# Moving the value projections of the context to the end of each phase and from ScalarE to VectorE

## Chip, cores and metric

The kernel runs on one core of a Trainium2 chip. The metric is the device time of one launch in microseconds; three runs of the kernel before gave a median of 672.33 us (671.04 to 673.13). The engines are named as in the profile: PE is TensorE's matmul, PEld its weight load, DVE is VectorE, ACT ScalarE, POOL GpSimd, SP the queue that starts most transfers.

## The reference

Two layers of gated cross attention run over x (4 batches of 256 tokens, 128 channels) with a context of 1601 tokens of 64 channels per batch. Every layer is an attention and a mixture of experts, each behind a layer norm and added with a tanh gate. Cut to its core:

```python
x = x + tanh(g_xattn[0]) * L0_xattn(layernorm(x), ctx)   # causal self attention + cross attention, 16 heads of 8
x = x + tanh(g_ffn[0])   * L0_ffn(layernorm(x))          # 8 experts, silu(gate) * up, grouped top 2
x = x + tanh(g_xattn[1]) * L1_xattn(layernorm(x), ctx, ctx)
x = x + tanh(g_ffn[1])   * L1_ffn(layernorm(x))          # 8 experts, exact gelu, top 2, a shared expert
# in each cross attention
k = ctx @ Wk + bk ;  v = ctx @ Wv + bv                   # 1601 x 128
y = softmax(q k^T / sqrt(8)) v                           # per head
```

## The kernel before

**Phases and units.** One phase is the attention of one batch in one layer. There are eight, in the order of two lanes: phases 0, 1 are layer 0 of batches 0, 1; 2, 3 are layer 1 of the same; 4 to 7 the same for batches 2 and 3. A phase of layer 0 has 60 units (8 of self attention, 52 of cross attention), one of layer 1 has 52. Two units make a cycle: TensorE computes the scores of four heads times two for one tile of 128 keys (`score_cycle`), ScalarE takes the exponential of three banks (1536 columns, the even unit) and of a fourth (512 columns, the odd one), and one cycle later TensorE multiplies them with the values (`value_cycle`). Scores of a cycle wait for the large exponential of the cycle before.

**Side steps.** Everything else is cut into steps that stand between the units: for phase F+1 the context turned (`ctxT`), keys (`keys`), values (`values`), layer norm (`ln_attn`), turned input (`xT_attn`), queries (`qk_self`, `q_cross`), and the splits of keys and queries into high and low parts; for phase F-1, whose attention is finished, its output (`yT`, `project`), norm, router and experts. All engines go through one list of steps in one order (`phase_slots`); each does its part of a step. TensorE's part of a step stands behind the scores (even unit) or behind the values matmuls (odd unit) of its cycle, and its queue is worked off in order, as are VectorE's and ScalarE's.

**The order** is written by hand: `FIRST` and `FIRST_REST` (prologue, for phase 0), `SECOND` (phase 0), `MIDDLE` (phases 1, 2, 5, 6: the experts of layer 0 are in it), `RESTART` (phases 3, 4: layer 1's feed-forward with a gelu, and the next batch's context), `FINISH` and `AT_END`. `side_slots` spreads a list over the units of its phase by weights: most steps weigh 10, a wait 4, a layer norm part 5, and `key_split`, `softmax` and `gelu` nothing. The last 7 units (`TAIL`) get no steps.

**Banks.** The results of side steps go through two banks, `spare`, in strict turn (`SPARE_PLACE`, numbered in the order of the list). A step on TensorE waits until the step two before it has been read (`spare_take`), and the reader waits until it is filled (`spare_wait`).

**Values.** `values` 0 to 3 project 4, 4, 4 and 1 tiles of 128 context tokens with 16 small matmuls per full bank (line 1421 through `columns`); ScalarE copies each bank into `v_cross` (line 806), leaving every ninth column, which holds ones. The first value cycle of the next phase's cross attention waits for the reads of the last two.

**The safe shift.** `key_split` 0 to 3 are VectorE's: the maximum and minimum of all keys (lines 931, 933), from them the bounds (`key_bounds`), the high part (941) and the low part (943), whose transfer into the score operands follows. `bound` multiplies those bounds with the signs of the queries on TensorE, `count` counts the heads whose bound is small, and `shift` reads the count into a register on TensorE and VectorE and branches. The step `gelu` does the routing of layer 1 on VectorE (`route1`, ends at line 1063), and on ScalarE the gelu between two table loads. `gateT` and `gated` bring its gates to the experts (lines 1558, 1272, 1565).

Of the kernel before, what the change touches and what calls it, by code (L numbers as in the profile page):

```python
# [11 lines left out]
ACT = mybir.ActivationFunctionType  # L12
# [3 lines left out]
B, T, C = 4, 256, 128  # L16
TT = T // P
S, CC = 1601, 64
H, D = 16, 8
# [123 lines left out]
def blend(*lists):  # L143

    at = [((k + 0.5) / len(steps), n, step) for n, steps in enumerate(lists) for k, step in enumerate(steps)]
    return [step for _, _, step in sorted(at, key=lambda v: v[0:2])]
# [17 lines left out]
def shift_steps(a, filler):  # L164

    return [("bound", a)] + filler[0:1] + [("count", 0)] + filler[1:3] + [("shift", 0)] + filler[3:]
# [8 lines left out]

SECOND = (blend([("turn", n) for n in range(TURNS)], LN_ATTN + CTX) + [("xT_attn", 0), ("qk_self", 0)]
          + blend(SELF_SPLIT, KEYS) + [("v_self", 0), ("q_cross", 0), ("bound", SELF)]
          + blend(VALUES + 3 * WAIT, KEY_SPLIT) + shift_steps(CROSS, 3 * WAIT))

MIDDLE = (KEYS[0:2] + WAIT + KEYS[2:3] + 2 * WAIT + [("yT", 0)] + WAIT + [("project", 0)] + LN_FFN[0:1] + KEYS[3:]  # L180
          + LN_FFN[1:2] + VALUES[0:1] + LN_FFN[2:] + [("xT_ffn", 0), ("router0", 0)] + experts0() + LN_ATTN[0:1] + VALUES[1:2]
          + LN_ATTN[1:2] + VALUES[2:3] + LN_ATTN[2:] + [("xT_attn", 0), ("q_cross", 0)] + VALUES[3:] + WAIT
          + shift_steps(CROSS, 3 * WAIT))

HIDDEN1 = [("xT_ffn", 0), ("hidden", 0), ("hidden", 1), ("hidden", 2), ("gelu", 0)]
EXPERTS1 = [("gated", 0), ("gated", 1), ("expert1", 0), ("expert1", 1)]
RESTART = (blend(CTX, LN_ATTN) + [("xT_attn", 0), ("qk_self", 0)] + blend(SELF_SPLIT, KEYS[0:3])
           + [("q_cross", 0), ("yT", 0)] + KEYS[3:] + [("project", 0), ("v_self", 0)] + LN_FFN + [("bound", SELF)]
           + HIDDEN1 + blend(VALUES + WAIT, KEY_SPLIT) + [("gateT", 0)] + shift_steps(CROSS, EXPERTS1))
FINISH = (8 * WAIT + [("yT", 0), ("project", 0)] + LN_FFN + WAIT + HIDDEN1 + 2 * WAIT + [("gateT", 0)] + EXPERTS1)  # L190
AT_END = ([("yT", 0), ("project", 0)] + LN_FFN + [("xT_ffn", 0), ("hidden", 2), ("gelu", 0), ("hidden", 0), ("hidden", 1),
          ("gateT", 0)] + EXPERTS1)
# [17 lines left out]
def side_slots(F):  # L210

    n = UNITS_OF[F]
    slots = [[] for _ in range(n)]
    first, steps = 0, side_steps(F)
    if F == 0:
        first = SELF_UNITS - 1
        for i, step in enumerate(FIRST_REST):
            slots[i * first // len(FIRST_REST)].append((PROLOGUE, step))
    total = sum(WEIGHT.get(kind, FULL) for kind, _ in steps)
    room = n - first - (TAIL if F < PHASES - 1 else 0)  # L220
    at = 0
    for step in steps:
        slots[first + min(at * room // total, room - 1)].append((F, step))
        at += WEIGHT.get(step[0], FULL)
    return slots


# [32 lines left out]
def flamingo(nc, x, ctx_512, g_xattn, g_ffn, Wk, bk, Wq, bq, Wv, bv, Wck, bck, Wcq, bcq, Wcv, bcv, Wp, bp,  # L260
             gate_w, w13, w2, W1q, b1q, W1k, b1k, W1v, b1v, W1o, b1o,
             gate1, Wf1, bf1, Wf2, bf2, Ws1, bs1, Ws2, bs2, route_scale, out):
    with ExitStack() as ctx:
# [476 lines left out]
        def _(act):  # L740
# [17 lines left out]
            def side(F, step):  # L758
# [29 lines left out]
                elif kind == "keys":  # L788
                    if i == 0:
                        wait_positive(act, k_split[CROSS], F + 1)  # L790
                        if F == PROLOGUE:
# [3 lines left out]
                    ps = spare_wait(act, use)  # L795
                    spare_free(act.activation(kf[:, c0:c1], ps[:, 0:c1 - c0], ACT.Identity,  # L796
                                              bias=qk_b[:, bias:bias + 1]), use)
                elif kind == "values":
                    if i == 0:
                        wait_positive(act, probs_used, FIRST_UNIT[max(F, 0)] // 2)  # L800
                        if F == 0:
                            spare_read(act, (F, "turn", TURNS - 1))
                    tiles = value_tiles(i)
                    k0, n, rows = tiles[0][0], len(tiles), tiles[0][1]
                    ps = spare_wait(act, use)
                    spare_free(act.activation(v_cross[lane][0:rows, k0:k0 + n, :, 0:D],  # L806
                                              ps[0:rows, 0:n * C].rearrange("p (t h d) -> p t h d", t=n, h=H),
                                              ACT.Copy), use)
                elif kind == "v_self":
                    wait_positive(act, probs_used, self_units_before(F) // 2)  # L810
                    ps = spare_wait(act, use)
# [42 lines left out]
        def _(dve):  # L854
# [268 lines left out]
            def side(F, name, groups):  # L1123
# [79 lines left out]
                        signs(CROSS)  # L1203
                elif kind == "key_split":
                    key_split(F, i)
                elif kind == "bound":
                    bound(use, i)
                    if i == SELF and F != PROLOGUE:
# [410 lines left out]
```

## Time and profile before

| | |
|---|---|
| median of three runs | 672.33 us (671.04 to 673.13) |
| profiled execution, its own time | 673.36 us |
| its span, first to last instruction | 671.3 us |
| granted TensorE clock, mean | 0.953 of full |
| busy: TensorE, ScalarE, VectorE | 556.1, 505.1, 338.2 us |
| exponentials (line 756) | 448, 432.4 us busy |
| value projections on TensorE | 31.1 us busy |

The span is what the views show; 2.1 us of the execution's own time lie around it. A row of a view gives a start in us from the span's start, a duration in us, the engine, the line of the kernel, the operation, and the tiles written and read; in brackets stands how long the engine was idle before it and what ended that.

### The profile page before, as it was taken

Reading aid. Unit: us, or ns where it says so; the run is one execution under the profiler, and the core shown is the slowest. Engines: PE = TensorE matmul, PEld = TensorE weight load, DVE = VectorE, ACT = ScalarE, POOL = GpSimd, SP = SyncE. Lnnn points to the kernel's source line nnn. Section 1 sums busy time; section 2 is a strip of 40 time slices with the busy share of each in tenths; the row PEclk is TensorE's granted clock in tenths of the full one; section 3 lists DMA queues with packets and bytes.
Section 4 is the critical chain, followed back from the end, with each engine's and each line's share of the span. In section 5 each row is a group of like instructions: output and inputs, shape, how many; then the busy total and the mean of one; then the engine's idle time right before and its main releaser. Section 6 shows DMA issues by size and latency. Waiting matters only on the chain. (4 is left out here: it accounts for less than half of the span.)

```text
span 671.3 us, 24053 instructions
## 1 busy us (share of the span) xinstructions
PE 556.1 (83%) x10635; PEld 314.9 (47%) x10635; DVE 338.2 (50%) x1034; ACT 505.1 (75%) x613; POOL 11.6 (2%) x32
## 2 busy tenths in 40 slices
PE   3669898899979998697978878889988999787746
PEld 2456553555535563344544445455544565333423
DVE  6561372585536754457435572276543775223143
ACT  2359998777798678698776897877789777899732
POOL 3000000000000000000000000000000000000000
PEclk9599998999999999899988989999999999999787
DMA  5374124003020041120401104000410031100000
GB/s 166 106 260 120 33 87 152 2 3 141 11 67 2 3 150 36 25 88 2 154 18 56 33 2 154 9 3 2 149 35 3 3 112 40 36 2 1 2 9 12
DMA packets 30191, 38.43 MB, mean 57 GB/s; under 512 B 10408, under 2 KB 26374, under 8 KB 30086
## 3 DMA queue, kind: packets, MB, share of 16 engines
q1 hardware_dynamic: 29510, 35.30, 16.0%
q8 instruction: 85, 1.39, 0.9%
q0 software_dynamic: 576, 1.57, 0.7%
q14 instruction: 20, 0.16, 0.1%
HBM read 6.77 MB, written 0.52 MB: 11 GB/s over the span
## 5 line engine op out<-in xcount | busy, mean ns | idle before, releaser
L756 ACT ACTIVATE probs<-score_ps 128x1536 f32<-128x1536 f32 (+1 forms) x448 | 432.4, 1011 | 95.4 <-PE score_ps L1324 80.9
L1357 PE MATMUL acc<-probs,vo 128*9 128x256 f32 (+1 forms) x3328 | 223.3, 386 | 17.7 <-ACT probs L756 10.1
L1324 PE MATMUL score_ps<-qo,ko 32*128 32x256 f32 (+1 forms) x1664 | 106.3, 329 | 37.4 <-ACT probs L756 32.8
L1357 PEld LDWEIGHTS acc<-probs,vo 128*9 128x9 f32 (+1 forms) x3328 | 81.5, 91 | 94.9 <-ACT probs L756 17.9
L1324 PEld LDWEIGHTS score_ps<-qo,ko 32*128 32x128 f32 (+1 forms) x1664 | 62.4, 182 | 111.2 <-ACT probs L756 84.2
L1421 PE MATMUL spare<-xT,w13T 128*32 128x256 f32 x1024 | 68.0, 383 | 4.6 <-DVE y L1111 2.3
L1029 DVE STREAM_TRANSPOSE turned<-acc 128x512 f32<-128x512 f32 x24 | 17.2, 717 | 63.4 <-PE acc L1357 63.2
L1421 PEld LDWEIGHTS spare<-xT,w13T 128*32 128x32 f32 x1024 | 28.8, 109 | 27.4 <-DVE hidT L1236 4.8
L1236 DVE SCALAR_TENSOR_TENSOR hidT<-qp_self,spare 128x512 f32<-128x512 f32 x32 | 22.0, 688 | 25.0 <-ACT qp_self L823 23.8
L1421 PE MATMUL spare<-w2T,hidT 128*32 128x128 f32 x1024 | 34.2, 274 | 0.2
L1242 DVE SCALAR_TENSOR_TENSOR hidT<-hidT,spare 128x512 f32<-128x512 f32 x32 | 22.0, 687 | 22.8 <-PE spare L1421 22.3
L1421 PE MATMUL spare<-w_cv,cxT 128*32 128x128 f32 (+1 forms) x816 | 31.1, 291 | 0.0
L1421 PEld LDWEIGHTS spare<-w2T,hidT 128*32 128x32 f32 x1024 | 27.6, 110 | 6.9 <-DVE hidT L1242 2.2
L1183 DVE TENSOR_TENSOR cxT<-spare,cxT 64x512 fp32r<-64x512 f32 (+2 forms) x20 | 9.8, 489 | 41.3 <-ACT cxT L786 40.6
L823 ACT ACTIVATE qp_self<-spare 128x512 f32<-128x512 f32 x32 | 19.0, 595 | 12.6 <-PE spare L1421 12.6
L796 ACT ACTIVATE kf<-spare,qk_b 128x512 f32<-128x512 f32 (+1 forms) x32 | 19.0, 598 | 11.6 <-PE spare L1509 11.5
L1421 PEld LDWEIGHTS spare<-w_cv,cxT 128*32 128x32 f32 (+1 forms) x816 | 24.7, 117 | 5.2 <-issue 0.5
L1509 PE MATMUL spare<-cxT,w_ck 128*128 128x512 f32 (+1 forms) x64 | 21.8, 430 | 2.6 <-DVE w_ck L1142 2.0
L1421 PE MATMUL spare<-ident,xn 128*32 128x128 f32 x256 | 11.7, 307 | 10.6 <-DVE xn L901 10.6
L1113 DVE SCALAR_TENSOR_TENSOR y<-spare,combine,y 128x128 f32<-128x128 f32 x56 | 17.0, 346 | 6.5 <-PE spare L1421 6.5
L806 ACT ACTIVATE vo<-spare 128x512 f32<-128x512 f32 (+1 forms) x32 | 16.7, 521 | 3.3 <-PE spare L1421 2.9
L1357 PE MATMUL acc<-probs,vo_self 128*9 128x256 f32 (+1 forms) x256 | 15.0, 357 | 2.2 <-DVE turned L1029 2.2
(191 smaller groups left out, 523.4 us busy)
## 6 DMA issues: line engine op xcount, KB each, us to landing
ko<-kp_cross SPq DMA_DIRECT2D x26, 800.5 KB, 5.8
raw<-in_L_ffn_w_weight SPq DMA_DIRECT2D x12, 256.0 KB, 3.3
qo<-qp_cross SPq DMA_DIRECT2D x24, 128.0 KB, 2.3
cx<-in_ctx SPq DMA_DIRECT2D x4, 384.0 KB
qo_self<-qp_self SPq DMA_DIRECT2D x12, 128.0 KB, 2.1
ko_self<-kp_self POOLq DMA_DIRECT2D x12, 128.0 KB, 2.5
qo<-zeros SPq DMA_DIRECT2D x8, 128.0 KB, 3.0
xs<-in_x SPq DMA_DIRECT2D x4, 128.0 KB, 2.6
```

The costliest lines, as they stand in the source:

```text
L756: act.activation(dst, src, ACT.Exp, scale=SCALE).then_inc(probs_ready, 1)
L796: spare_free(act.activation(kf[:, c0:c1], ps[:, 0:c1 - c0], ACT.Identity, bias=qk_b[:, bias:bias + 1]), use)
L806: spare_free(act.activation(v_cross[lane][0:rows, k0:k0 + n, :, 0:D], ps[0:rows, 0:n * C].rearrange("p (t h d) -> p t h d", t=n, h=H), ACT ...
L823: act.activation(gate_tanh, ps[:], ACT.Tanh, scale=0.5).then_inc(tanh_ready, 1)
L1029: dve.transpose(turned[:].rearrange("p n b w -> p (n b w)"), acc[:]).then_inc(acc_read, 1)
L1113: ins = dve.scalar_tensor_tensor(ffn[lane][:, t, :], src, combine[:, t, e:e + 1], ffn[lane][:, t, :], ALU.mult, ALU.add)
L1236: spare_free(dve.scalar_tensor_tensor(hidT[:, i % 2, :, :].rearrange("p c t -> p (c t)"), gate_tanh, 1.0, ps[:], ALU.add, ALU.mult), use)
L1242: spare_free(dve.scalar_tensor_tensor(hid, hid, 0.5, ps[:], ALU.mult, ALU.mult), use)
L1324: mm = pe.matmul(score_ps[0:keys, at:at + nq], k_op[rows, PAIR * g + n, kt * P:kt * P + keys], q_op[rows, PAIR * g + n, q0:T], start=(n == ...
L1357: mm = pe.matmul(acc[32 * i:32 * i + D + 1, T * n + q0:T * n + T], v_op[0:keys, kt, h, :], probs[0:keys, k % PROBS, at:at + nq], start=(kt ...
L1421: mm = pe.matmul(out[c:d], w[:, c:d], x, start=start, stop=stop, skip_group_check=True)
L1509: mm = pe.matmul(ps[:, 0:c1 - c0], ck_w[layer_of(F + 1)][:, n, :], cxT[lane][:, c0:c1], start=(n == 0), stop=(n == 1))
```

## The change

The four `values` steps leave their places in `SECOND`, `MIDDLE` and `RESTART` and go to the end of each list, which puts them last in the order of the two banks, behind `shift`. `side_slots` no longer spreads them by weight, but sets them 7, 6, 4 and 2 units before the end of the phase. In the lists waits stand in for some of them, so that the weights of the other steps sum to less and each list is spread anew: in phase 0 by 40 less, in the middle phases by 24, in phases 3 and 4 by 36. The copy out of the bank becomes a `tensor_copy` on VectorE, in the prologue's four steps as well, which keep their places.

```diff
 SECOND = (blend([("turn", n) for n in range(TURNS)], LN_ATTN + CTX) + [("xT_attn", 0), ("qk_self", 0)]
           + blend(SELF_SPLIT, KEYS) + [("v_self", 0), ("q_cross", 0), ("bound", SELF)]
-          + blend(VALUES + 3 * WAIT, KEY_SPLIT) + shift_steps(CROSS, 3 * WAIT))
+          + blend(3 * WAIT, KEY_SPLIT) + shift_steps(CROSS, 3 * WAIT) + VALUES)
...
-          + LN_FFN[1:2] + VALUES[0:1] + LN_FFN[2:] + [("xT_ffn", 0), ("router0", 0)] + experts0() + LN_ATTN[0:1] + VALUES[1:2]
-          + LN_ATTN[1:2] + VALUES[2:3] + LN_ATTN[2:] + [("xT_attn", 0), ("q_cross", 0)] + VALUES[3:] + WAIT
-          + shift_steps(CROSS, 3 * WAIT))
+          + LN_FFN[1:2] + WAIT + LN_FFN[2:] + [("xT_ffn", 0), ("router0", 0)] + experts0() + LN_ATTN[0:1] + WAIT
+          + LN_ATTN[1:2] + WAIT + LN_ATTN[2:] + [("xT_attn", 0), ("q_cross", 0)] + 2 * WAIT
+          + shift_steps(CROSS, 3 * WAIT) + VALUES)
...
-           + HIDDEN1 + blend(VALUES + WAIT, KEY_SPLIT) + [("gateT", 0)] + shift_steps(CROSS, EXPERTS1))
+           + HIDDEN1 + blend(2 * WAIT, KEY_SPLIT) + [("gateT", 0)] + shift_steps(CROSS, EXPERTS1) + VALUES)
...
-    first, steps = 0, side_steps(F)
+    first, steps = 0, [step for step in side_steps(F) if step[0] != "values"]
...
+    for at, step in zip((0, 1, 3, 5), VALUES if F < PHASES - 1 else ()):
+        slots[n - TAIL + at].append((F, step))
     return slots
...
-                    ps = spare_wait(act, use)
-                    spare_free(act.activation(v_cross[lane][0:rows, k0:k0 + n, :, 0:D],
-                                              ps[0:rows, 0:n * C].rearrange("p (t h d) -> p t h d", t=n, h=H),
-                                              ACT.Copy), use)
...
+                    ps = spare_wait(dve, use)
+                    spare_free(dve.tensor_copy(v_cross[lane][0:rows, k0:k0 + n, :, 0:D],
+                                               ps[0:rows, 0:n * C].rearrange("p (t h d) -> p t h d", t=n, h=H)), use)
```

The units of the steps that the text below speaks of, before and after, worked out from the lists and weights:

| phase | step | before | after |
|---|---|---|---|
| 0 | self bound, key splits 0 to 3, cross bound, count, shift | 41, 43, 46, 48, 49, 49, 51, 52 | 46, 47, 47, 48, 49, 49, 50, 52 |
| 1, 5 | last expert, turned input, cross query, bound, count, shift | 41, 47, 47, 50, 51, 52 | 43, 47, 48, 49, 51, 52 |
| 2, 6 | last expert, turned input, cross query, bound, count, shift | 35, 39, 40, 42, 43, 44 | 36, 40, 40, 42, 43, 44 |
| 3 | gelu, key splits 0 to 3, gates turned, cross bound, first gated step, shift | 28, 30, 31, 33, 35, 35, 36, 37, 42 | 33, 33, 33, 33, 34, 34, 35, 36, 42 |
| 4 | gelu, key splits 0 to 3, gates turned, cross bound, first gated step, shift | 33, 35, 37, 39, 41, 42, 43, 44, 50 | 38, 38, 39, 39, 40, 40, 41, 42, 50 |
| 4 | first context turn | 0 | 1 |
| 0 | values 0 to 3 | 42, 43, 45, 46 | 53, 54, 56, 58 |
| 1, 5 | values 0 to 3 | 9, 43, 45, 48 | 53, 54, 56, 58 |
| 2, 6 | values 0 to 3 | 7, 36, 38, 41 | 45, 46, 48, 50 |
| 3 | values 0 to 3 | 28, 30, 31, 33 | 45, 46, 48, 50 |
| 4 | values 0 to 3 | 33, 35, 37, 39 | 53, 54, 56, 58 |

## Rows read from the trace of the kernel before

**Rows 1.** The page: busy us of each engine, share of the span, instructions.

```profile
PE 556.1 (83%) x10635; PEld 314.9 (47%) x10635; DVE 338.2 (50%) x1034; ACT 505.1 (75%) x613; POOL 11.6 (2%) x32
```

**Rows 2.** Waits: who waited for whom, us in total, times, longest.

```profile
ACT probs L756 <- PE score_ps L1324: 80.9, 95, 4.6
...
PE spare L1421 <- DVE xn L901: 10.6, 9, 4.5
...
PE acc L1357 <- ACT vo L806: 1.1, 2, 0.5
```

**Rows 3.** The copies of the values, and VectorE's nearest operation on a bank.

```profile
L806 ACT ACTIVATE vo<-spare x32: 265/599/629, 33.1 to 570.2; 128x512 f32<-128x512 f32 x24, 65x128 f32<-65x128 f32 x8
...
L1236 DVE SCALAR_TENSOR_TENSOR hidT<-qp_self,spare 128x512 f32<-128x512 f32 x32 | 22.0, 688 | 25.0 <-ACT qp_self L823 23.8
```

**Rows 4.** Windows: length, busy us of PE, PEld, DVE, ACT, POOL, granted clock, DMA.

```profile
190.75:192.81 2.06, 1.49 (x28) 0.60 (x25) 0.00 (x0) 1.94 (x2) 0.00 (x0) 1.00 0.06 20
48.19:104.82 56.63, 52.80 (x1108) 33.15 (x1102) 24.08 (x68) 52.83 (x70) 1.63 (x3) 0.97 0.26 79
270.23:309.64 39.41, 31.83 (x542) 16.56 (x544) 21.39 (x76) 30.92 (x38) 1.63 (x3) 0.96 0.16 49
...
395.70:399.80 4.10, 3.98 (x56) 2.45 (x56) 3.82 (x10) 2.80 (x4) 0.00 (x0) 0.58 0.01 4
```

**Rows 5.** The chain that ended last, in phase 6's experts: start, us, what.

```profile
551.44 0.86 PE acc L1357 x16
552.30 0.87 PE spare L1421 x32
553.17 0.44 PE score_ps L1324 x7
```

**Rows 6.** Timeline of phase 2, from its last expert to the shift.

```profile
249.35 1.08 PE L1421 MATMUL spare<-w2T,hidT 128*32 128x128 f32 x32
...
253.11 1.08 PE L1421 MATMUL spare<-w_cv,cxT 128*32 128x128 f32 x32
...
255.57 0.64 PE L1421 MATMUL spare<-ident,xn 128*32 128x128 f32 x16 [0.52 <-DVE xn L901]
...
256.83 0.64 PE L1421 MATMUL spare<-xT,w_q 128*32 128x256 f32 x8 [0.18 <-DVE xT L1169]
...
262.50 1.05 PE L1357 MATMUL acc<-probs,vo 128*9 128x256 f32 x16 [0.97 <-issue]
```

**Rows 7.** Timeline of phase 0, from the self bound to the count.

```profile
92.31 0.28 PE L1528 MATMUL spare<-q_sign,bounds 128*48 128x256 f32 x1
...
94.77 1.82 DVE L931 TENSOR_REDUCE k_range<-kf 128x1 f32<-128x1601 f32 x1 [0.57 <-DVE q_sign L962]
...
99.36 0.23 DVE L923 TENSOR_SCALAR bounds<-head_of,k_range 128x16 fp32r<-128x16 f32 x1
...
103.72 0.23 PE L1532 MATMUL spare<-ones,safe 16*1 16x1 f32 x4
```

**Rows 8.** Timeline of phase 3, behind the gelu.

```profile
313.78 0.57 ACT L806 ACTIVATE vo<-spare 128x512 f32<-128x512 f32 x1
314.18 0.18 DVE L1063 TENSOR_TENSOR combine<-e_rank,red_r 128x16 f32<-128x16 f32 x1
...
322.37 0.42 DVE L1272 COPY xn<-spare 9x256 f32<-9x256 f32 x1 [0.16 <-PE spare L1558]
...
324.20 1.06 PE L1565 MATMUL spare<-ident,combine 128*32 128x128 f32 x32
```

**Rows 9.** Timeline of phase 4's first cycles.

```profile
345.45 1.41 DVE L1183 TENSOR_TENSOR cxT<-spare,cxT 64x512 fp32r<-64x512 f32 x2 [6.96 <-ACT cxT L786]
...
347.70 1.14 PE L1357 MATMUL acc<-probs,vo_self 128*9 128x256 f32 x16 [2.20 <-DVE turned L1029]
```

**Rows 10.** Timeline of the prologue: the keys' low part, and the scores behind their transfer.

```profile
36.60 1.83 DVE L943 TENSOR_TENSOR kp_cross<-kf,kp_cross 128x1601 fp32r<-128x1601 f32 x1 [0.22 <-DVE bounds L923]
...
47.65 0.51 PE L1324 MATMUL score_ps<-qo,ko 32*128 32x256 f32 x8 [3.32 <-DMA ko<-kp_cross]
```

More of the change, by code:

```diff
@@ L797, in side @@
                                               bias=qk_b[:, bias:bias + 1]), use)
[L798 to L804, printed above, removed]
-                    ps = spare_wait(act, use)
-                    spare_free(act.activation(v_cross[lane][0:rows, k0:k0 + n, :, 0:D],
-                                              ps[0:rows, 0:n * C].rearrange("p (t h d) -> p t h d", t=n, h=H),
-                                              ACT.Copy), use)
                 elif kind == "v_self":
@@ L1205, in side @@
                     key_split(F, i)
+                elif kind == "values":
+                    if i == 0:
+                        wait_positive(dve, probs_used, FIRST_UNIT[max(F, 0)] // 2)
+                        if F == 0:
+                            spare_read(dve, (F, "turn", TURNS - 1))
+                    tiles = value_tiles(i)
+                    k0, n, rows = tiles[0][0], len(tiles), tiles[0][1]
+                    ps = spare_wait(dve, use)
+                    spare_free(dve.tensor_copy(v_cross[lane][0:rows, k0:k0 + n, :, 0:D],
+                                               ps[0:rows, 0:n * C].rearrange("p (t h d) -> p t h d", t=n, h=H)), use)
                 elif kind == "bound":
```

## The prediction

> **What bounds the kernel now.** The page's busy shares come first: TensorE 83%, ScalarE 75%, VectorE 50% [rows 1]. No engine is full, so the bound has to be found stretch by stretch. The waits say where ScalarE's idle time comes from: 95 waits of its exponentials for TensorE's score matmuls, 80.9 us [rows 2]. The exponentials are the clock of the kernel: one cycle (two units) needs a 1536-column and a 512-column one.
>
> The stretches have three kinds of cycle, and the reader should see each. In a quiet one (the first of [rows 4], one cycle in phase 1's last units) ScalarE is busy 1.94 of 2.06 us and TensorE 1.49. I take 2.05 us as the floor of a cycle. TensorE has about 0.55 us free in it. In a crowded one the chain runs on TensorE alone [rows 5]: values 0.86, a side step 0.87 (1.0 with its start), scores 0.44. So a cycle with one full side step is 0.44 + 0.86 + 1.0 = 2.30 us (0.25 over the floor), and with two 3.30 (1.25 over). In the third kind TensorE stands at the head of its queue for VectorE: the layer norm [rows 6], the key split [rows 7], the routing [rows 8]. TensorE's steps run in written order, so nothing passes such a wait. That third kind decides here.
>
> **The reads themselves.** 32 reads leave ScalarE: 24 of 599 ns and eight short ones of 265, together 16.7 us. The nearest VectorE row is 688 ns for 512 columns out of a bank [rows 3]; the copy has one operand less but a strided target. Bounds: 0.6 and 0.75 us; I take 0.69, some 18 us in all. In the tails VectorE has no work, so there it is hidden. In the prologue it is not (below).
>
> **Tail, seven phases.** The projections were in the middle; now they stand 7, 6, 4 and 2 units before the end, in quiet cycles. Three full ones cost 0.25 each; the fourth has one tile (0.4 us) and fits. But in phases 0, 1, 2, 5 and 6 the first is in the cycle of the shift, where TensorE already loses 0.97 us reading the flag (the last of [rows 6]); nothing is free there, so it costs its whole 1.0. Tail: +1.5 in those five, +0.75 in phases 3 and 4.
>
> **Middle phases 1, 2, 5, 6.** Here the four projections were cheap, as they ran while TensorE would wait for a layer norm. In phase 2 the last expert starts at 249.35, two projections follow (the second at 253.11), and at 255.57 TensorE still waits 0.52 us for the norm [rows 6]. The norm is a chain on VectorE, 5.1 us from the expert's end (250.43) whatever TensorE does. With the projections gone the expert moves back one unit and its turn still needs the same chain: the turn slips by about 1.2 us, and the cross query behind it (which waits another 0.6 for the copy, 256.83) takes the bound and count along by 0.3. So +1.5 in phases 2 and 6; with the tail +3.0 each. In phases 1 and 5 the steps move closer: the count and bound come at units 51 and 49 behind a query at 48 that was at 47; I find +1.65 at the turn and +1.55 at the bound, where about 1.3 was paid before, for turn and query in one slot (the 0.52 and 0.6 of phase 2 are the same waits): +1.9. One crowded step fewer in sixteen cycles gives back 0.95. With the tail, +2.5 each. The four phases: +11.0. Bounds: +4 (the norm's cover costs nothing, tail only, less the 0.95 twice) and +14.
>
> **Phase 0.** Forty weight units of values are gone from the schedule, so the steps ahead of the self bound spread out, and those behind it close up. The stretch of 22 cycles before the shift took 56.63 us [rows 4], 11.5 over the floor. Spread out, the part to the bound's unit 46 is 18 cycles; counted by kind (first cycle 1.35 as now, seven single turns 1.75, context and turn 2.0, keys four times 0.35, the rest 1.0) it is 7.5 over: -4.0. Behind it lies the chain. From the self bound on TensorE (92.31) to the count (103.72) VectorE does the bound, the signs, two reductions of the keys, their bounds, copy and subtraction: 11.4 us, working without a gap from 94.77 on [rows 7]. Five cycles lay between; now it is units 46 to 50, two cycles, 4.1 us. TensorE stops first at the cross bound (which needs the bounds after 99.36), then at the count: 11.4 - 4.1, about +7.4. The tail adds 1.5, less the 1.0 that a low clock cost at this shift before: +0.5. Phase 0: +3.9.
>
> **Phases 3 and 4.** The same happens behind the gelu. Between the routing's last operation (314.18) and VectorE's copy of the turned gates (322.37) lies the whole key split, 8.2 us [rows 8]; the gated step (324.20) needs that bank. Before, the split was spread over some seven units, with the projections between. Now gelu, split and gates stand in two units. ScalarE resumes 0.8 us behind the routing without the projection's 0.57 us, and the gated step's place comes 2.6 us later: it would wait for 8.7 us and is due at 3.4. That is +5.2 in phase 3 and, with one more unit between, +4.7 in phase 4.
> What they gain: in phase 3 the 14 cycles to the gelu took 39.41 us, 10.7 over the floor [rows 4]; spread over 16 they are 7.6 over (the self turn no longer holds a score back, 1.5; bound, turn and hidden step no longer share units, 1.5): -3.1. The reads in the gelu stall and the crowded projections: -1.1. Tail +0.75. Phase 3: +1.75.
> In phase 4 the context's steps move behind VectorE's output of the last group. Before, the context's subtraction (1.41 us) stood ahead of the transpose, and TensorE waited 2.20 us for it [rows 9]. That wait goes, and the steps behind follow: -4.0 (bounds -2.2, the wait alone, and -4.5). The spreading gives -1.5, half of phase 3's, the projections, two of them in the slow stretch behind the gelu (the last of [rows 4]), -2.3. With +4.7 and the tail: -2.4.
>
> **Prologue.** VectorE now copies two banks (1.38 us) inside the key split that ends with the subtraction at 36.60; the keys' transfer starts after it, and TensorE waits 3.32 us for its landing at 47.65 [rows 10]. Up to +1.4; other loads share the nine us from the subtraction's end (38.43) to the landing, so +0.8.
>
> **Sum:** 0.8 + 3.9 + 5.0 + 6.0 + 1.75 - 2.4 = +15.0 us. The span of 671.3 becomes 686.3, and with the 2.1 us around it (673.36 - 671.3) 688.4. The profiled execution is 1.0 above the median shown (672.33): 687.3, forecast 687.
>
> **Clock.** Behind the stop at phase 4's gelu the granted clock was 0.58 of full over 4.1 us, and the value matmuls ran at half rate (the last of [rows 4]). That is 1.2 GHz for most of it; it cost some 1.8 us (4.10 against 2.30 for a cycle with one step). Whether the new stops bring such falls the rows don't tell; the sum holds none, rival 3 does.
> The Trainium skill ("TensorE: Matmul & The Clock Gate", "What's actually happening") calls the throttled clock the default that activity releases; by that rule each of the three new stops brings a fall, and the time is 692; the row of phase 4 agrees with it.
>
> **Rivals.**
> 1. *Faster.* The bound is ScalarE plus crowded cycles; the steps leave both. Each full projection taken from a crowded cycle saves 0.87 to 1.0. If 18 of the 21 lay in such cycles and the split's chain found cover, -16 - 2 and the tail +9.0 make -9: 663. It decides if TensorE's waits at the cross bound in phase 0 and the gated steps in phases 3 and 4 stay under 1 us. For it: 16.7 us less on ScalarE. Against it: TensorE waited for that read 1.1 us in all [rows 2], and the chains of [rows 6 to 8]. Chance 0.14.
> The Trainium skill ("Perfetto Trace Analysis", "Identifying the Most-Contended Engine") would relieve the engine with the highest occupancy; of ScalarE and VectorE that is ScalarE, and by that rule moving 16.7 us off it is a gain of up to that much, 656. The trace's 80.9 us of ScalarE waiting for scores speaks against it.
> 2. *No change.* Phase 4's gain repeats at other phase starts, another 4 us each in phases 0 and 3, and the middle phases cost only their tail: 672. Chance 0.06.
> 3. *Slower still.* Two falls of the clock at each of the three long stops in phases 0, 3 and 4, 1.8 us each: +11, 698; with one each, +5.4: 692. Chance 0.20 for 690 or more.
> 4. *A new wait at the phase start:* the next phase's first value matmul waits for VectorE's last copies. Against it: at least two cycles (4 us) between, for 0.7 us. 0.02, within rival 3.
> My forecast holds 0.60. Faster 0.14, same 0.06, slower 0.80; what counts as a change here is 0.3%, 2 us. The range leaves out rivals 1 and 2: 674 to 698. The lower end is 687.3 with the middle phases at +4 instead of +11, a third less at the stops of phases 0 and 3 (4.2), no cost in the prologue and 1 us more from phase 4; the upper end is rival 3.
>
> **What the profile after would show.** Right: ScalarE about 488 us busy, VectorE about 356, TensorE unchanged; in phase 0 TensorE idle some 3 to 4 us at the cross bound and again at the count; in phases 3 and 4 the gated step waiting for the gates' copy; TensorE's waits for the layer norm well over the 10.6 us of before [rows 2]; tail cycles of 2.3 us; phase 4 shorter than before. Wrong: no wait at bound and count, or middle phases equal to or shorter than before; then the projections were not cover but load.

## The result and the profile after

The changed kernel takes 697.17 us (median of four executions, 693.14 to 699.17) against 671.68 for the kernel before beside it: ratio 1.037 [1.032, 1.042], slower. Forecast were 687 us and a range to 698. The direction and the mechanism came out; the size was 15 us where 25 were lost, and most of this section and the next asks where the other ten are.

The profiled execution has 697.68 us and a span of 695.8, 24.5 more than before. The page's first line, and the waits of the engines that set the pace (answers to [rows 1, 2]):

```profile
PE 564.7 (81%) x10635; PEld 318.2 (46%) x10635; DVE 356.0 (51%) x1066; ACT 490.9 (71%) x581; POOL 11.5 (2%) x32
```

```profile
ACT probs L758 <- PE score_ps L1325: 125.7, 107, 4.9
...
PE spare L1422 <- DVE xn L892: 15.8, 10, 4.5
PE spare L1528 <- DVEq L916: 10.7, 4, 4.4
...
PE spare L1559 <- DVE combine L1054: 6.0, 2, 3.2
PE spare L1566 <- DVE xn L1273: 4.2, 2, 2.1
```

ScalarE is 14.2 us less busy and waits 44.8 us more for scores. TensorE has three waits that were small or absent: for the bounds of the keys (line 916), for the routing (1054) and for the copy of the gates (1273). Note its busy time too: the same 10635 matmul rows took 8.6 us longer than before. The work is the same and the clock isn't: 0.925 in the mean, 0.953 before.

The windows give the phases one by one (each from its first large exponential to that of the next; columns as in [rows 4]). Before:

```profile
31.15:115.14 83.99, 72.70 (x1491) 44.98 (x1483) 37.61 (x104) 69.28 (x91) 1.63 (x3) 0.94 0.42 133
115.14:196.95 81.81, 73.36 (x1471) 42.05 (x1468) 45.23 (x134) 64.05 (x78) 0.00 (x0) 1.00 0.14 46
196.95:270.23 73.28, 67.30 (x1326) 37.72 (x1330) 43.83 (x134) 57.75 (x70) 0.00 (x0) 1.00 0.13 44
270.23:342.78 72.55, 58.36 (x1103) 32.08 (x1104) 38.59 (x121) 59.69 (x72) 1.63 (x3) 0.98 0.20 66
342.78:426.79 84.01, 68.00 (x1245) 37.64 (x1234) 40.01 (x121) 65.77 (x79) 1.63 (x3) 0.94 0.15 51
426.79:508.60 81.81, 73.35 (x1471) 42.04 (x1467) 45.24 (x134) 64.06 (x77) 0.00 (x0) 1.00 0.11 39
508.60:581.85 73.25, 67.30 (x1326) 37.71 (x1330) 42.59 (x127) 57.74 (x69) 0.00 (x0) 1.00 0.13 44
581.85:671.32 89.47, 62.45 (x1092) 32.11 (x1085) 27.49 (x98) 57.96 (x64) 0.00 (x0) 0.86 0.02 5
```

After:

```profile
31.13:121.69 90.56, 73.89 (x1491) 45.16 (x1483) 41.78 (x112) 65.15 (x84) 1.62 (x3) 0.90 0.39 123
121.69:204.69 83.00, 73.46 (x1471) 41.81 (x1467) 47.55 (x138) 62.15 (x73) 0.00 (x0) 1.00 0.14 45
204.69:283.13 78.44, 68.89 (x1326) 38.51 (x1330) 46.07 (x138) 56.03 (x66) 0.00 (x0) 0.98 0.12 41
283.13:360.19 77.06, 60.65 (x1100) 33.65 (x1102) 40.84 (x125) 58.28 (x68) 1.62 (x3) 0.89 0.19 62
360.19:443.95 83.76, 67.74 (x1245) 37.01 (x1233) 42.44 (x125) 64.28 (x75) 1.62 (x3) 0.90 0.15 51
443.95:530.29 86.34, 77.45 (x1471) 43.39 (x1468) 47.56 (x138) 62.20 (x74) 0.00 (x0) 0.94 0.11 38
530.29:607.55 77.26, 68.38 (x1326) 38.28 (x1330) 44.92 (x131) 56.02 (x65) 0.00 (x0) 0.98 0.12 41
607.55:695.75 88.20, 60.63 (x1092) 31.48 (x1086) 27.48 (x98) 57.95 (x64) 0.00 (x0) 0.87 0.02 5
```

| phase | forecast | after less before |
|---|---|---|
| 0, with the prologue | +4.7 | +6.6 |
| 1 and 5 | +2.5 each | +1.2 and +4.5 |
| 2 and 6 | +3.0 each | +5.2 and +4.0 |
| 3 | +1.75 | +4.5 |
| 4 | -2.4 | -0.25 |
| 7 | 0 | -1.3 |
| sum | +15.0 | +24.5 |

Phases 1 and 5 have the same steps in the same units. Before, both take 81.81 us. After, phase 1 takes 83.00 at a full clock and phase 5 takes 86.34 at 0.94, with 4 us more of TensorE's busy time for the same 1471 matmul rows. Two places make nearly all of the 3.3 us. The first is the turn behind the norm of the feed-forward, two cycles from unit 10, in phase 1 and in phase 5:

```profile
134.52:141.98 7.46, 5.65 (x116) 3.08 (x120) 3.72 (x17) 4.47 (x6) 0.00 (x0) 1.00 0.01 2
456.85:466.79 9.94, 8.13 (x116) 4.00 (x120) 4.25 (x19) 4.58 (x7) 0.00 (x0) 0.66 0.01 2
```

The second is the turn behind the next layer norm and the bound behind that:

```profile
185.75:193.04 7.29, 4.45 (x78) 2.13 (x82) 4.64 (x19) 3.88 (x5) 0.00 (x0) 1.00 0.02 7
510.33:518.49 8.16, 5.94 (x78) 2.78 (x82) 4.64 (x19) 3.88 (x4) 0.00 (x0) 0.79 0.02 6
```

So the 3.3 us between two equal phases come with TensorE's fall to 1.2 GHz at a stop, and one execution can have it in one of them and not in the other. The wait alone doesn't tell: at the first place TensorE stood 1.16 us for the norm in phase 1 and 1.17 in phase 5.

That also limits what the table can say. Phase 0 with before's steps took 83.99 us here at a clock of 0.94, but 81.59 at 0.98 in the profile of run 4 below and 86.51 at 0.92 in that of the fastest kernel; phase 3 with before's steps took 72.55 at 0.98, and 75.28 at 0.91 in run 4. One pair of profiles fixes these two phases only to 2 or 3 us.

**The stops.** Timeline of phase 0 (answers to [rows 7]); the bracket is the idle time ahead of the row:

```profile
100.86 1.82 DVE L924 TENSOR_REDUCE k_range<-kf 128x1 f32<-128x1601 f32 x1
...
103.93 0.45 PE L1528 MATMUL spare<-q_sign,bounds 128*48 128x256 f32 x1 [4.45 <-DVEq L916]
...
105.37 1.94 ACT L758 ACTIVATE probs<-score_ps 128x1536 f32<-128x1536 f32 x2 [4.93 <-PE score_ps L1325]
...
107.95 0.23 PE L1533 MATMUL spare<-ones,safe 16*1 16x1 f32 x4 [2.63 <-DVE safe L962]
```

TensorE stands 4.45 us at the cross bound while VectorE reduces the keys, ScalarE's next exponential comes 4.93 us late, and the count stops it again. In phase 3 (answers to [rows 8]) there are three stops in three cycles, for the routing, the bounds and the gates:

```profile
330.24 0.60 PE L1559 MATMUL spare<-ident,combine 128*9 128x128 f32 x2 [3.23 <-DVE combine L1054]
...
335.40 0.45 PE L1528 MATMUL spare<-q_sign,bounds 128*48 128x256 f32 x1 [2.73 <-DVEq L916]
...
338.88 1.93 PE L1566 MATMUL spare<-ident,combine 128*32 128x128 f32 x32 [2.10 <-DVE xn L1273]
```

Windows of phase 3 show both sides, five cycles from unit 22 (the hidden steps; before, the gelu too) and the three from unit 32. Before they take 17.79 and 6.81 us; after, 11.64 and 18.01, the latter at a clock of 0.62 (before first, after below). As the gelu's long cycle (6.52 us before) has moved from the first window into the second, the two have to be read together: 24.60 us before, 29.65 after.

```profile
301.14:318.93 17.79, 13.45 (x294) 8.02 (x298) 12.49 (x35) 15.04 (x19) 0.00 (x0) 1.00 0.01 2
318.93:325.74 6.81, 6.04 (x118) 3.27 (x114) 4.90 (x9) 5.97 (x9) 0.00 (x0) 1.00 0.35 135
```

```profile
313.35:324.99 11.64, 10.60 (x194) 5.28 (x191) 7.61 (x28) 9.68 (x11) 0.00 (x0) 1.00 0.01 3
324.99:343.00 18.01, 9.43 (x112) 4.54 (x112) 12.33 (x29) 9.85 (x12) 0.00 (x0) 0.62 0.20 76
```

In phase 2 (answer to [rows 6]) the turn of the next input waits 1.79 us for the norm, where 0.52 were paid before, and its slot with the query behind it takes 6.37 us. A tail cycle with one projection takes 2.31 (a quiet one 2.06, [rows 4]). VectorE's copy of a full bank takes 691 ns (the prediction bounded it by 0.6 and 0.75). In the prologue TensorE's wait for the keys' transfer ends at 48.79, 1.14 later than in [rows 10]. In the order of this paragraph:

```profile
266.50 0.64 PE L1422 MATMUL spare<-ident,xn 128*32 128x128 f32 x16 [1.79 <-DVE xn L892]
```

```profile
196.95:199.26 2.31, 2.31 (x74) 1.77 (x68) 0.93 (x2) 1.35 (x2) 0.00 (x0) 1.00 0.18 47
```

```profile
L1205 DVE COPY vo<-spare x32: 280/691/693, 33.4 to 605.8; 128x512 f32<-128x512 f32 x24, 65x128 f32<-65x128 f32 x8
```

```profile
48.79 0.80 PE L1325 MATMUL score_ps<-qo,ko 32*128 32x256 f32 x8 [3.02 <-DMA ko<-kp_cross]
```

And at phase 4's start (answers to [rows 9]) VectorE's transpose now stands ahead of the context's subtraction, and the value matmuls no longer wait:

```profile
361.25 0.72 DVE L1020 STREAM_TRANSPOSE turned<-acc 128x512 f32<-128x512 f32 x1 [1.73 <-PE acc L1358]
...
362.74 1.04 PE L1358 MATMUL acc<-probs,vo_self 128*9 128x256 f32 x16
...
363.36 1.41 DVE L1174 TENSOR_TENSOR cxT<-spare,cxT 64x512 fp32r<-64x512 f32 x2 [0.78 <-ACT cxT L788]
```

### The profile page after: what moved, and what is told of

The parts are those of the page before. It is cut to its first block and busy times, and to the rows that moved or that the text cites. A ratio compares the mean times of both kernels' runs of the same rounds, so it can differ in the third digit from the quotient of the medians.

```text
span 695.8 us, 24054 instructions
## 1 busy us (share of the span) xinstructions
PE 564.7 (81%) x10635; PEld 318.2 (46%) x10635; DVE 356.0 (51%) x1066; ACT 490.9 (71%) x581; POOL 11.5 (2%) x32
## 5 line engine op out<-in xcount | busy, mean ns | idle before, releaser
L1358 PE MATMUL acc<-probs,vo 128*9 128x256 f32 (+1 forms) x3328 | 230.0, 393 | 13.9 <-ACT probs L758 8.9
L1325 PE MATMUL score_ps<-qo,ko 32*128 32x256 f32 (+1 forms) x1664 | 107.9, 334 | 30.6 <-ACT probs L758 26.6
L1358 PEld LDWEIGHTS acc<-probs,vo 128*9 128x9 f32 (+1 forms) x3328 | 84.9, 92 | 90.4 <-ACT probs L758 17.9
L1205 DVE COPY vo<-spare 128x512 f32<-128x512 f32 (+1 forms) x32 | 18.9, 590 | 35.5 <-PE spare L1422 35.3
L1422 PEld LDWEIGHTS spare<-w_cv,cxT 128*32 128x32 f32 (+1 forms) x816 | 23.1, 114 | 5.3 <-issue 1.8
L1422 PE MATMUL spare<-ident,xn 128*32 128x128 f32 x256 | 12.4, 321 | 15.8 <-DVE xn L892 15.8
L1528 PE MATMUL spare<-q_sign,bounds 128*48 128x256 f32 x12 | 4.2, 354 | 16.7 <-DVEq L916 10.7
```

The lines of the kernel that those rows point to most:

```text
L1205: spare_free(dve.tensor_copy(v_cross[lane][0:rows, k0:k0 + n, :, 0:D], ps[0:rows, 0:n * C].rearrange("p (t h d) -> p t h d", t=n, h=H)), use)
L1325: mm = pe.matmul(score_ps[0:keys, at:at + nq], k_op[rows, PAIR * g + n, kt * P:kt * P + keys], q_op[rows, PAIR * g + n, q0:T], start=(n == ...
L1358: mm = pe.matmul(acc[32 * i:32 * i + D + 1, T * n + q0:T * n + T], v_op[0:keys, kt, h, :], probs[0:keys, k % PROBS, at:at + nq], start=(kt ...
L1422: mm = pe.matmul(out[c:d], w[:, c:d], x, start=start, stop=stop, skip_group_check=True)
```

## The experiments

**1. The engine alone.** Before's places, VectorE reads the banks.

```diff
-                    spare_free(act.activation(v_cross[lane][0:rows, k0:k0 + n, :, 0:D],
...
+                    spare_free(dve.tensor_copy(v_cross[lane][0:rows, k0:k0 + n, :, 0:D],
```

> The values keep the places of before; only the engine that reads their bank is VectorE's (0.59 us for a full bank on VectorE in the profile after, 0.60 on ScalarE before). My theory (the places made the loss, not the engine): the prologue gives +1.4 as in the profile after, the reads of 0.6 us now stand between the key splits' parts in phases 0, 3 and 4 (+1 each), ScalarE loses 17 us of work that it mostly did while it waited for scores (-1 to -2): 674, range 671 to 677, ratio near 1.003; clock near 0.95. Rival (ScalarE's load is a bound of before): 662 to 667, ratio 0.985 to 0.993. Second rival (the engine makes the loss, through VectorE's longer queue): 680 or more, ratio over 1.012.

Measured: 685.4 us (681.6 to 687.67), ratio 1.017 [1.013, 1.021]. My theory failed: half as much as the whole change loses comes with the engine alone. The 0.59 us that I expected for a full bank is the mean of full and short banks; a full one takes 0.69. The rival with ScalarE's load as a bound failed too, since 12 us less of its busy time (492.9 against 505.1) bought nothing that shows.

**2. The places alone.** The places of after, ScalarE reads the banks.

```diff
-                    spare_free(dve.tensor_copy(v_cross[lane][0:rows, k0:k0 + n, :, 0:D],
...
+                    spare_free(act.activation(v_cross[lane][0:rows, k0:k0 + n, :, 0:D],
```

> The places of after, with ScalarE reading the banks as before. My theory (the places made the loss): the stops at bound, count and gates and their low clock stay, only the prologue gives back its 1.4 us, and a read of 0.6 us on ScalarE in a tail cycle that TensorE bounds costs nothing: 695.5, range 691 to 699, ratio 1.03 to 1.04; clock near 0.925, phase 0 about 90 us long. Rival (the engine makes the loss): 676 or less, ratio under 1.007. Rival (ScalarE is the bound of the tail cycles): 0.6 us in each of 28 tail steps more than after, 712.

Measured: 699.89 us (697.97 to 704.16), ratio 1.041 [1.036, 1.045], clock 0.921. The places alone make the whole loss. The two halves don't add: 13 and 27 us apart, 25 together. VectorE's reads are dear in the old places and cost nothing in the tail, where the ratio is no worse with them than without.

**3. The tail with every other step held.** After, with empty steps in the lists that weigh as much as the values did.

```diff
+HOLD = [("hold", 0)]
...
-          + blend(3 * WAIT, KEY_SPLIT) + shift_steps(CROSS, 3 * WAIT) + VALUES)
+          + blend(4 * HOLD + 3 * WAIT, KEY_SPLIT) + shift_steps(CROSS, 3 * WAIT) + VALUES)
```

The same in `MIDDLE` and `RESTART`.

> The values stand in the tail and VectorE reads them, as in after, but a step that does nothing holds the weight of each in its old place, so that every other step has the unit that it had before. My theory (the loss is the other steps drawn together, which stop TensorE, and the low clock behind the stops): the stops at cross bound, count and gates are as in before, no low clock is new; tail +9, prologue +1.4, and -7 for 21 projections gone from cycles that were partly full: 675.5, range 672 to 680, ratio 1.005; clock 0.945 or more. Rival (the projections were cover in the middle, and the tail cycles cost too, wherever the others stand): 687 or more, ratio over 1.022, with waits for the layer norm of some 15 us and a clock near 0.93.

Measured: 679.38 us (678.47 to 680.75), ratio 1.009 [1.006, 1.013], clock 0.943 to 0.948: my theory, at the upper end of its range. This divides the loss: 7 us are the values' own move with VectorE's reads, 18 are the other steps' new units alone (with the clock that goes with them), which nobody would look for in a diff that moves the values. Waits for the norm were 13.1 us here, between the 10.6 of before and the 15.8 of after.

**4. VectorE in the middle phases alone.** Run 1 needed a reason. Before's places; in ScalarE's list of steps the first line of the diff, in VectorE's the last.

```diff
-                elif kind == "values":
+                elif kind == "values" and F not in (1, 2, 5, 6):
...
+                elif kind == "values" and F in (1, 2, 5, 6):
```

> Before's places; VectorE reads the banks of phases 1, 2, 5 and 6 only, ScalarE the others as before. With VectorE in all phases before's places gave 685.4, 13 more than before. Theory A (the projections stand between the parts of the layer norms there, so VectorE's queue waits for a bank and reads it ahead of the norm's next part, and TensorE waits for the norm): 0.75 to 1.2 us at each of two norms in four phases, 6 to 9 in all: 679 to 682, ratio 1.009 to 1.014, TensorE's waits for the norm over 15 us. Theory B (the loss is in the prologue and the key chains of phases 0, 3, 4): 671 to 674, ratio under 1.003.

Measured: 681.65 us (680.89 to 683.02), ratio 1.013 [1.008, 1.018]: theory A. VectorE's timeline in phase 2, between two steps of the norm's Newton iteration, and TensorE's turn behind it:

```profile
255.65 0.16 DVE L898 SCALAR_TENSOR_TENSOR rstd<-rs_t,rstd 128x2 f32<-128x2 f32 x1
255.84 0.69 DVE L1214 COPY vo<-spare 128x512 f32<-128x512 f32 x1
256.45 0.15 DVE L896 TENSOR_TENSOR rs_t<-rstd 128x2 f32<-128x2 f32 x1
```

```profile
257.69 0.65 PE L1431 MATMUL spare<-ident,xn 128*32 128x128 f32 x16 [1.71 <-DVE xn L901]
```

The copy pushes the next step from 255.84 to 256.45, and an earlier copy did so once already; the wait for the norm is 1.71 us where [rows 6] have 0.52. The cycles concerned are 0.84 and 0.86 us longer in phase 1, 0.73 and 1.19 in phase 2, and the same to 0.01 in phases 5 and 6: 7.2 us. In phases 1 and 5 the cycle behind the first of them is 1.69 us longer as well, with TensorE at a clock of 0.65 in it. What run 1 lost beyond the middle phases, some 4 us, isn't placed. The Trainium skill ("PSUM — Partial Sum Buffer", "Engine vs sequencer instructions") calls VectorE's queue strictly first in, first out; the rows agree, since a copy that nobody waits for soon delays a norm that TensorE waits for at once.

**5. Phase 4's gain alone.** Before, with phase 4's first steps one unit later.

```diff
+    if F == 4:
+        for u in range(8, 0, -1):
+            slots[u] = slots[u - 1]
+        slots[0], slots[1] = slots[1][0:1], slots[1][1:]
     return slots
```

> The kernel before with one change: the first six steps of the next batch's context in phase 4 stand one unit later, where the changed kernel has them by its new weights. My theory (the gain in phase 4 of the changed kernel comes from there: the wait at its start, 16.8 us to the eighth unit before, 12.9 after, is gone): 668, range 667 to 669.5, ratio 0.994. Rival (the wait moves to the next step, the layer norm or the context's second turn): 671 to 672.5, ratio 0.999 to 1.001.

Measured: 668.96 us (666.5 to 672.92), ratio 0.995 [0.992, 0.997]. The second cycle of phase 4 takes 1.86 us instead of 5.60, and these 3.7 us are the 3.6 of the median. The step that gains in the changed kernel is the context's, and has nothing to do with the values.

**6. The clock.** After, with matmuls that nobody reads put into TensorE's long waits.

```diff
+FILL = {(0, "bound", CROSS): 12, (0, "count", 0): 7, ...}
...
+                filler = FILL.get(use, 0)
+                if filler:
+                    ps = spare_take(pe, use)
+                    for _ in range(filler):
+                        pe.matmul(ps[:, 0:P], ident[:], ident[:], start=True, stop=True, skip_group_check=True)
```

> The changed kernel, with matmuls that nobody reads (identity by identity, 128 columns, an estimate of 0.27 us each from the gates' turn) put into TensorE's long waits: 12 and 7 of them at phase 0's cross bound and count, 8, 5 and 6 at the gates' turn, cross bound and gated step of phases 3 and 4, 3 and 4 at the norms of the middle phases; each lot is shorter than the wait it stands in. The steps keep their places. The question is what of the changed kernel's 25 us is the low clock behind the stops. In that kernel's profile 91 us from the first exponential on are at 1.2 GHz, in before 50; equal phases (1 and 5, 2 and 6) of one run differ by 0.2 to 0.55 us for each us at the low clock. Theory A (low clock is about 11 of the 25, and it comes from TensorE standing still): the falls of phases 0, 3, 4 and at the norms go, clock 0.94 or more, 685 to 691, ratio 1.019 to 1.028. Theory B (the waits alone are the loss): the time stays at 696 to 699, ratio 1.035 or more, also where the clock is higher. If the clock stays near 0.925, neither is decided.

Measured: 696.42 us (693.78 to 698.32), ratio 1.034 [1.030, 1.038], at a clock of 0.957 in the profile. By the time it looks like theory B. But the fillers at the gated steps lengthened their cycles by 2.2 and 1.2 us, and so a second form left these out:

> The changed kernel with unread matmuls in TensorE's waits as in the first filled form, but without the six in front of each gated step of phases 3 and 4: there they came behind a wait of their own of 2.2 to 2.5 us for the bank and lengthened those two cycles by 2.2 and 1.2 us. In that form the clock was 0.957, yet the time only 0.8 under the changed kernel's. Theory A (the low clock's share of the loss is real, and the fillers' own cost hid it: 3.4 us at the gated steps and one stall of 1.9 us in the last cycles of phase 0 that nothing in the profile explains): 690 to 693.5, ratio 1.024 to 1.030. Theory B (the low clock is no part of the loss, or so small that fillers can't win it): 695 to 698, ratio 1.032 or more.

Measured: 694.5 us (692.9 to 695.77), ratio 1.031 [1.026, 1.036], clock 0.957 in the profile: between the two theories, and its interval overlaps that of after. What the profile can say is more. The three cycles of phase 0's stop, in after and in the filled form:

```profile
98.50:105.37 6.87, 2.38 (x26) 1.01 (x26) 6.33 (x13) 1.94 (x3) 0.00 (x0) 0.86 0.22 76
105.37:110.79 5.42, 2.84 (x32) 1.20 (x36) 3.27 (x7) 1.94 (x3) 0.00 (x0) 0.50 0.51 191
110.79:114.54 3.75, 3.75 (x60) 2.25 (x57) 1.03 (x3) 1.94 (x3) 0.00 (x0) 0.61 1.03 352
```

```profile
97.26:103.60 6.34, 4.77 (x51) 3.61 (x51) 5.83 (x12) 1.94 (x2) 0.00 (x0) 1.00 0.24 83
103.60:108.40 4.80, 3.38 (x42) 2.31 (x42) 3.07 (x6) 1.94 (x2) 0.00 (x0) 1.00 0.33 137
108.40:111.21 2.81, 2.40 (x60) 1.72 (x64) 1.73 (x5) 1.94 (x2) 0.00 (x0) 1.00 1.00 349
```

16.04 us become 13.95 at a full clock, with the fillers in them: by this the low clock's part of the stop is 2.1 us, and the stop itself, 7.0 us in the first two cycles (6.34 and 4.80 against 2.06 each), stays. Phases 5 and 1 come out equal here (83.21 and 83.14), phases 2 and 6 too (76.78 and 76.81), so 5.1 us of the four middle phases in after were clock (about 4) and a stall that nothing explains (one cycle of phase 2 is 1.1 longer than in phase 6). The filled form pays for it with a stall of its own, 1.91 us inside one projection of phase 0's tail, in both filled forms at the same place and not in after:

```profile
116.39 0.30 PE L1427 MATMUL spare<-w_cv,cxT 128*32 128x128 f32 x2 [1.91 <-issue]
```

In phases 3 and 4 the clock still fell, behind the gated step above all (0.93 and 0.94 in the mean, some 10 us of each phase at half rate), so their part wasn't won.

**7. A version that beats both.** Run 5 pointed to phase starts, run 6 to the clock. First, the start of phase 3 moved like that of phase 4.

```diff
-    if F == 4:
+    if F in (3, 4):
-        for u in range(8, 0, -1):
+        for u in range(F + 4, 0, -1):
```

> The kernel before with the first context turn and the steps behind it one unit later in phase 4 (as in the run of that alone, 668.96) and in phase 3 as well, where TensorE waits 2.8 us at the second cycle in that run's profile while VectorE waits for ScalarE's copy of the context ahead of the turn of the last sums. Theory A (the same wait as in phase 4): 665.5, range 664 to 667.5, ratio 0.987 to 0.992. Theory B (in phase 3 the layer norm behind it is the next wait, 2.1 us now, and takes the gain): 668 to 670, ratio 0.993 to 0.996.

Measured: 668.12 us (666.53 to 671.57), ratio 0.991 [0.988, 0.994]. No difference to run 5 that could be told. In the profile the second and third cycle of phase 3 are 3.9 and 1.8 us shorter than in run 5's, and the fourth is 3.6 longer, with a wait of 2.85 us for the norm in it; phase 3 as a whole takes 72.56 us, before 72.55. That is theory B: the norm behind is the next wait.

Then fillers in four waits of that kernel:

> The kernel with both phase starts moved, and unread matmuls (as in the filled form of the changed kernel) in four long waits: 12 at the prologue's first bound (4.9 us), 5 at phase 3's turned input (2.1), 6 and 12 at the last phase's output and turned input (2.3 and 4.5). Theory A (a low clock behind these waits costs time also in the kernel before; about 27 us of low clock lie behind them): 1 to 4 us under the run without them, ratio 0.983 to 0.989. Theory B (what follows those waits is bound by VectorE, ScalarE or transfers): the same as without them within 1 us. If the fillers outlast the waits: 1 to 3 more.

Measured: 670.3 us (668.15 to 672.82), ratio 0.994 [0.991, 0.997], 2.2 us more than without fillers. The lot in the prologue outlasted its wait (the first exponential starts at 34.63, before at 31.15); the others shortened their phases. Next, phase 4's values alone at the end of their phase, with the others held:

> The kernel before with both phase starts moved, and in phase 4 alone the values at the end of the phase, read by VectorE, with the other steps held in their units. In the held form of the changed kernel phase 4 took 80.4 us (84.0 before), the same as with the start moved alone. Theory A (the two gains are different: the start's wait, and the projections gone from the cycles of the key splits): 1 to 2.5 us under the run with both starts moved (668.1), 666, ratio 0.985 to 0.990. Theory B (the held form's gain in phase 4 was a fall of clock that did not happen in that one execution): 667.5 to 669, ratio 0.991 to 0.994.

Measured: 668.42 us (663.27 to 671.66), ratio 0.993 [0.990, 0.996]: theory B, nothing gained. The same with three lots of fillers, without that of the prologue:

> The same with unread matmuls in three waits: 5 at phase 3's turned input, 6 and 12 at the last phase's output and turned input. With a fourth lot in the prologue, which delayed the first exponential by 3.5 us, such fillers shortened phase 3 by 0.9 and the end by 1.4 us in one profile. Theory A (low clock behind these waits costs time): 1.5 to 2.5 us under the run without fillers, 664, ratio 0.982 to 0.988. Theory B: no difference of more than 0.7 us.

Measured: 664.25 us (661.84 to 665.58), ratio 0.985 [0.980, 0.990], clock 0.964 in the profile: theory A, and the fastest of all. What the fillers do shows at the kernel's end, where TensorE waits for VectorE and then works alone. From the start of the last cycle's large exponential to the end, before and here:

```profile
642.50:671.32 28.82, 14.04 (x262) 8.12 (x256) 12.05 (x45) 5.46 (x9) 0.00 (x0) 0.73 0.05 11
```

```profile
635.97:662.08 26.11, 15.11 (x298) 10.86 (x291) 12.04 (x45) 5.45 (x9) 0.00 (x0) 1.00 0.05 13
```

36 more rows of matmuls (298 against 262; the 18 fillers stand as two rows each) and 2.7 us less, at a clock of 1.00 instead of 0.73. Last, without phase 4's values at the end:

> The values as before in all phases, read by ScalarE; both phase starts moved, and unread matmuls in the same three waits as in the fastest run (664.25), which had phase 4's values at its end as well. Theory A (that part was worth nothing, as the two runs without fillers, 668.12 and 668.42, say, and the fillers are worth 4 us through the clock): 663 to 665.5, ratio 0.983 to 0.988, clock 0.96 or more. Theory B (the gain needs phase 4's values at the end): 666.5 to 668.5, ratio 0.989 to 0.994.

Measured: 665.61 us (663.71 to 668.47), ratio 0.990 [0.987, 0.994], between the two theories. The intervals of the last two overlap, so whether phase 4's tail adds anything once the fillers are in stays open. Nor do the profiles decide it: with the tail, phase 4 is 3.6 us shorter (77.64 against 81.19), and phase 0, in which the two kernels are alike, 3.8 longer. And fillers don't hold the clock in every execution: the same lots at the kernel's end leave the stretch shown above at 27.62 us and a clock of 0.85 in this run's profile. Both kernels with the three lots are faster than before and after.

## Why the prediction was right, and where it was not

**Bound and direction: right.** ScalarE waits for scores, and TensorE stands in written order behind VectorE's chains. Rival 1 is refuted by the result, and in run 1 ScalarE's 12 us less gave no gain. Rivals 2 and 4 didn't come either: no other phase start gains its 4 us, and no wait of the value matmuls for VectorE's copies shows. The Trainium skill's rule named with rival 1 ("Perfetto Trace Analysis", "Identifying the Most-Contended Engine") would have given up to 16.7 us; of ScalarE (75% busy) and VectorE (50%) it picks the one that waits for the other engines.

**The reads: right in price and place.** 0.69 us, and no cost in the tails that shows (run 2). What the prediction didn't ask is what they would cost elsewhere; run 4 answers.

**Tail: a little over.** In phases 3 and 4 the tail cycles are 0.75 us longer, as forecast. Where the first projection stands in the shift's cycle, the forecast is 1.5; with every other step held (run 3) phases 1 and 6 pay 1.36 and 1.40, and in the changed kernel the four middle phases pay 0.8 to 1.25.

**Middle phases: the sum near at a full clock.** 11.0 forecast; the four phases of the filled form stand 9.8 us above before (1.3, 3.5, 1.4, 3.6), under the forecast in phases 1 and 5, over it in 2 and 6. Run 3 bears out that the projections were cover: with every other step in its old unit, phase 6 takes 74.67 us at a full clock, 1.42 more than before, and 1.40 of that are the tail. At its norms the cycle that loses a projection gets shorter by as much as the one with the wait gets longer (0.72 us at the first norm, 0.26 at the second). The 14.9 in the profile are the 9.8, the clock and the stall.

**Phase 0: right in sum.** The chain was +7.4; the two stopped cycles measure 7.0 at a full clock. The part spread out gave back 3.45 us (units 10 to 46: 49.12 before, 45.67 after) where 4.0 were forecast. The 2.1 of clock at the stop are about what is missing from 4.7 to 6.6, as far as one pair of profiles tells.

**Phases 3 and 4: the mechanism right, both terms too favourable.** The sum counted each phase in two stretches, up to the gelu's cycle and from it on. Phase 3 from the gelu on before, then both stretches after (the first stretch before, 39.41 us, is in [rows 4]):

```profile
309.64:342.78 33.14, 26.53 (x565) 15.52 (x566) 17.21 (x46) 28.77 (x34) 0.00 (x0) 1.00 0.25 87
283.13:324.99 41.86, 34.57 (x590) 17.95 (x592) 22.08 (x78) 34.87 (x42) 1.62 (x3) 0.96 0.15 46
324.99:360.19 35.20, 26.08 (x514) 15.70 (x518) 18.76 (x48) 23.41 (x26) 0.00 (x0) 0.81 0.23 81
```

Counted over the floor of 2.05 us a cycle, as the prediction does, the first stretch goes from 10.7 us (14 cycles) to 9.1 (16 cycles): 1.65 gained where 3.1 were forecast. The second goes from 8.5 (12 cycles) to 14.7 (10 cycles): 6.2 lost where 4.85 were forecast. In phase 4 the same count gives 4.9 gained of 5.5, and 4.65 lost for 3.15. The sum has one wait, at the gated step; there are three, at the gates' turn, the cross bound and the gated step, at a clock of 0.62. The net missed by 2.75 and 2.15, part of it clock: of the 1.45 us missing in phase 3's first stretch, the second cycle has 1.35 (5.92 against 4.57 us, at a clock of 0.71 against 1.00), and in run 4, with before's steps, that cycle takes 5.93 at 0.71 too. The start of phase 4 was -4.0 and measures -3.8; run 5 confirms its cause.

**Prologue:** +0.8, measured 1.1 at the end of TensorE's wait, within the bounds given.

**The step that failed: the clock, put at nothing.** The prediction had it as rival 3, at 0.20, with two falls of 1.8 us at each of three stops, and left it out of the sum. The falls came, at all three stops and at the norms of the middle phases, where no one had priced them. "TensorE unchanged", one of the signs it named, failed with it: its busy time for the same work is 8.6 us longer, the equal phases 1 and 5 differ by 3.3, phase 0's stop gives 2.1. In the profile the low clock makes up some 7 of the 9.5 us that the sum lacks (2.1 in phase 0, about 4 in the middle phases, at least 1 in phases 3 and 4, whose filled stops at units 34 and 40 were 0.5 shorter each); by the filled form's median, 2.7 lower, it is some 3 to 5, the form's own stall of 1.9 added back at the upper end. Taken the other way, the filled form has a mean clock of 0.97 from the first exponential on, before 0.96, and its span is still 19.7 us over before's, 17.8 without the stall, so that 4.8 to 6.7 of the 24.5 went with the clock. Between these the size stays open; what isn't clock has to lie in the other terms, those of phases 3 and 4 first. The Trainium skill ("TensorE: Matmul & The Clock Gate", "What's actually happening") calls the low clock the default that activity releases; the traces agree as far as they go, with a clock of 0.50 in the cycle behind phase 0's bound. The 692 of one fall per stop was nearer than the 687 of the sum, and the 698 of two falls, the upper end of the range, is nearest of all; that is luck, as phase 0's stop cost 2.1 us of clock where two falls would be 3.6, and the rest came from the middle phases and from stops that were priced too low.

## What to carry to other kernels

A step that is removed from a hand-spread list moves all others: work out their new places first, and look for chains on another engine that now have fewer cycles under them; here that was 18 of 25 us. Where a change gives TensorE new waits, price each of them twice, with the matmuls behind it at a full clock and at 1.2 GHz. Where such a wait can't be removed, matmuls that nobody reads can pay for themselves if they are shorter than the wait. Which engine should read a bank was decided here not by occupancy but by what stands behind the read in that engine's queue. And before a phase's difference is explained, see how much the same phase differs between two profiles in which its steps are the same.

## What the runs showed of the hardware

- Executions of one program, and equal phases of one execution, differ together with the clock: four executions of after run from 693.14 us at a clock of 0.936 to 699.17 at 0.923, and the kernel's last stretch, from its last large exponential on, took 28.82 us at 0.73, 27.62 at 0.85 and 26.11 at 1.00 (the last two with fillers in it).
- TensorE has stalls of 0.7 to 1.9 us inside a run of equal matmuls that no wait in the trace explains; the two filled forms of after have one at the same place, and after and run 2, with the same steps there, have none.
- A 128 by 128 by 128 float matmul on the identity stands in the trace as two rows, each 0.275 us long in the median and up to 0.58 where the clock was low. The rows overlap: 24 of them, 12 matmuls, took 2.94 us.
